# Nine users of one PSUM bank moved to other fills of a causal attention, and two heads' score products alternated in a differential one

## The chip, the cores and the metric

The kernel runs on one core of a Trainium2 chip. Its engines are TensorE (PE, matrix products; PEld is its weight load), VectorE (DVE), ScalarE (ACT), GpSimd (POOL) and SyncE (SP, which issues the DMAs). Each works through its own queue in order, and they wait for each other by semaphores. The metric is device time in microseconds; three runs of the kernel before took 2973.28, 2976.36 and 2980.1 us.

## The reference

Eight sequences of 512 tokens with 256 features go through two layers. Each layer is an attention and a mixture of experts, each with its input added back and a layer norm:

```python
x = _layernorm(x + _L0_attn_ref(x, ...), axis=-1)
x = _layernorm(x + _L0_ffn_ref(x, ...), axis=-1)
x = _layernorm(x + _L1_attn_ref(x, ...), axis=-1)
x = _layernorm(x + _L1_ffn_ref(x, ...), axis=-1)
```

The change touches the two attentions. The first is differential: four heads of 64 (two pairs), rotary embedding on q and k, and per pair the difference of two softmaxes.

```python
scores = jnp.einsum('bhtd,bhsd->bhts', q, k) / SCALING      # SCALING = 128 ** -0.5
probs = jax.nn.softmax(scores, axis=-1).reshape(b, H, 2, t, t)
diff = probs[:, :, 0] - lam * probs[:, :, 1]
attn = jnp.einsum('bhts,bhsd->bhtd', diff, v)               # then rms norm, weight, wout
```

The second is causal, with 16 heads of 16 features; after it the router of the last experts takes a softmax over 64 logits and keeps the top eight.

```python
scores = jnp.where(causal, jnp.einsum('bhqd,bhkd->bhqk', q, k) / np.sqrt(HEAD_DIM), -jnp.inf)
out = jnp.einsum('bhqk,bhkd->bhqd', jax.nn.softmax(scores, axis=-1), v)
```

## The kernel before

Four stages follow each other: the first attention (0 to 455 us of the profiled execution), the experts of layer 0 (to 1167), the second attention with its router (to 1797.3, and a tail to 1848.2), and the experts of layer 1 (to 2977.8). Products that need full precision are made of three: each operand is split into a high and a low part, and high·high, low·high and high·low are added in PSUM. PSUM has eight banks of 128x512 numbers.

**The first attention.** A batch is eight units u: a pair of heads and a quarter of 128 queries. For each unit TensorE makes the scores of the two heads (`scores`, products at L215) from rows 0 to 63 and rows 64 to 127 of q and k, three products a head, into two banks. VectorE takes both heads' negated row maxima in one instruction (L431) and multiplies them by the scale into a bias (L434). ScalarE's exponential reads the bank with that bias and the scale and adds up its rows. VectorE then forms, one unit behind, a reciprocal (L440), a coefficient (L442) and the difference of the two (L447); TensorE transposes the difference (L277) and ScalarE copies it. The query weights come first in `w_raw`, which ScalarE rounds to the high part (L361).

**The second attention** (`attend_and_route`, L1228). The 16 heads of a batch are four groups, one group a step p (0 to 3), and a step is 12 fills f: four heads by three widths of causal tile. All engines walk the same grid of batch, step and fill, each in its own queue. `over_batches` (L1313) runs batches 0 and 1, a loop over 2 to 6, batch 7, two more steps in which only the last two groups are weighed, and an end, `after()`. In a fill TensorE makes scores (L1471, banks 0 to 2), whose row maxima VectorE takes (L1829); the same scores transposed (L1484, banks 3 to 5), to which the row of peaks has been added as one more row of q and k, so that ScalarE's exponential (L1709) needs no other operand; and, two steps behind, weighs the values of an earlier group (L1506, bank 6) after GpSimd has masked them (L1974, L1977).

Everything else of a batch goes through bank 7, called SHARED, one user after the other, at places that `shared_bank` on TensorE writes out by step and fill:

- `peak_rows` (L1491): row maxima of a group transposed into a row; ScalarE's `copy_peaks` (L1715) copies it, SyncE's `row_of_peaks` stores and loads it into the stacks of q and k.
- `project` (L1516): four products of the next batch, q and k in two halves; VectorE's `products` (L1815) multiplies them with the rotary table, GpSimd's `rotate` adds, ScalarE's `high_part` and VectorE's `low_part` split, SyncE's `store_part` stores them and `load_stack` loads the stacks.
- `values` (L1523) and `values_T` (L1529): the values, copied by ScalarE, transposed and copied again.
- `outputs` (L1537): the output projection of the batch before, two query tiles at a time, behind `normalised` (L1845), which needs the sums packed (`pack`), inverted (`reciprocals`) and spread (`store_recip`, `spread_recip`); then `sums` (L1849) and `results`, the layer norm.
- `transposed` (L1545), `route_T`, `logits_back`, `comb_T` (L1566): x transposed, its logits, the logits by token, and at last the shares of the router by expert. Their readers are `low_results` (L1862), `copy_logits_T`, `shift` (L1877 to L1879), `exponentials`, `shares` (L1884 to L1894) and `copy_comb_T`; `store_share` sends the result to memory.

A user of the bank waits for the reader of the one before, for instance

```python
if f == 4 and more:
    wait(pe, s.peaks_copied, group(b, 0))
    project(b + 1, 0, 0, SHARED)
```

The other engines have the matching places in their own `step`.

Of the kernel before, what the change touches and what calls it, by code (L numbers as in the profile page):

```python
# [8 lines left out]
ALU = mybir.AluOpType  # L9
# [5 lines left out]
P = 128  # L15
# [118 lines left out]
def differential_attention(nc, keep, x_dram, xT_dram, w_dram, rope_dram, lam_dram, subln_dram, ident_dram):  # L134


    with ExitStack() as ctx:
        def sb(name, shape, dt=F32):
# [24 lines left out]
        bias = sb("bias", [P, UN, 2])  # L163
# [19 lines left out]
            rounded w_lo proj_ready proj_read rotated high_ready low_ready v_ready v_copied scores_ready max_ready bias_ready exp_done recip_ready coef_ready  # L183
# [21 lines left out]
        def _(pe):  # L205
            def scores(b, u):
                pair, qt = divmod(u, QT)
                if u >= 2:
                    pe.wait_ge(s.exp_done, 2 * (UN * b + u - 1))
                for m in range(2):  # L210
                    head = 2 * pair + m
                    rows = slice(HALF * (head % 2), HALF * (head % 2) + HALF)
                    q, k = (rows, head // 2, slice(P * qt, P * qt + P)), (rows, 2 + head // 2)
                    for n, (a, x) in enumerate(split_products(high[q], low[q], high[k], low[k])):
                        last = nc.tensor.matmul(ps[:, 2 * (u % 2) + m, :], a, x, start=n == 0, stop=n == 2)  # L215
                last.then_inc(s.scores_ready, 1)
# [130 lines left out]
        def _(act):  # L347
# [74 lines left out]
        def _(dve):  # L422
# [5 lines left out]
            def biases(b, u):  # L428
# [4 lines left out]
                dve.wait_ge(s.max_ready, UN * b + u + 1)  # L433
                nc.vector.tensor_scalar(bias[:, u, :], neg_max[:, u, :], SCALE0, None, ALU.mult).then_inc(s.bias_ready, 1)  # L434
# [793 lines left out]
def attend_and_route(nc, keep, ident, router_dram, share_dram, columns, w_dram, wo_dram, rope_dram, ident_dram, mask_dram,  # L1228
# [14 lines left out]
    with ExitStack() as ctx:  # L1243
# [86 lines left out]
        def _(sp):  # L1330
# [87 lines left out]
            def step(b, p, scored, weighed, last, more, routed):  # L1418
                if routed and p == 2:
                    store_share(b - 2)  # L1420
# [12 lines left out]
                if more and p == 1:  # L1433
                    store_part(b + 1, 1)
                if done:
                    spread_recip(*done)
                if more and p == 2:
                    store_part(b + 1, 2)
                    store_part(b + 1, 3)
                if p == 3 and last:  # L1440
                    keep_result(b - 1)
# [18 lines left out]
        def _(pe):  # L1460
# [71 lines left out]
            def outputs(b, pair):  # L1532
                pe.wait_ge(s.attn_ready, 2 * (b + 1))
                for t in range(2):
                    at = P * (2 * pair + t)
                    for c in range(G // 2):
                        last = nc.tensor.matmul(ps[:, SHARED, D * t:D * t + D], attnT[:, c, at:at + P], wo[:, c, :],  # L1537
                                                start=c == 0, stop=c == G // 2 - 1)
                last.then_inc(s.y_ready, 1)
# [29 lines left out]
            def shared_bank(b, p, f, scored, last, more, routed):  # L1569

                if p == 0:
                    if f == 0 and routed:
                        logits_back(b - 2)
                    if f == 2 and routed:
                        pe.wait_ge(s.l_copied, b - 1)
                    if f == 2 and last:
                        peak_rows(b - 1, 3)
                    if f == 4 and more:
                        wait(pe, s.peaks_copied, group(b, 0))
                        project(b + 1, 0, 0, SHARED)  # L1580
                    if f == 7 and more:
                        pe.wait_ge(s.proj_read, 4 * b + 5)
                        project(b + 1, 0, 1, SHARED)
                    if f == 10 and scored:
                        if more:
                            pe.wait_ge(s.proj_read, 4 * b + 6)
                        else:
# [564 lines left out]
```

## Time and profile before

| | |
|---|---|
| median of three runs | 2976.36 us (2973.28 to 2980.1) |
| profiled execution, and its span | 2979.52 us, 2977.8 us |
| PE, DVE, ACT, POOL busy over the span | 2528.8, 1663.1, 1211.3, 635.3 us |
| first attention | 0 to 455 us |
| experts of layer 0 | 455 to 1167 us |
| second attention and router | 1167 to 1797.3 us |
| experts of layer 1, which the change leaves alone | 1848.2 to 2977.8 us |

All durations below are read from the one profiled execution. The page's strip of forty slices shows the stages and TensorE's granted clock in tenths of full speed (9 is nine tenths or more, 2.4 GHz being full):

```profile
PE   7788774799999994877777774999999999999997
PEclk9789896899999995877777776999999999999998
```

A matrix engine that is busy in 75% of the time at a clock of 0.78 has two losses, and they are told apart by a table of windows: busy time, clock and idle time by batch. What it waited for is in the grouped waits, and where in the timeline.

### The profile page before, as it was taken

How to read it: one execution, taken by the hardware profiler on the slowest of the kernel's cores; microseconds unless marked ns; L12 is line 12 of the kernel's file. 1: busy time of each engine (PE TensorE's matmuls, PEld its weight loads, DVE VectorE, ACT ScalarE, POOL GpSimd, SP SyncE). 2: the span in 40 equal slices, each digit the busy share in tenths (PEclk: the TensorE clock that was granted, in tenths of full speed). 3: DMA queues.
4: the chain of work that ended last, by engine and by line, in shares of the span. 5: the costliest groups of instructions: out<-in, count | busy, mean ns of one | idle time of the engine just before them, and what ended most of it. 6: DMA issues, size and time to landing. Idle time of an engine off the chain costs nothing. (4 is left out here: it accounts for less than half of the span.)

```text
span 2977.8 us, 42785 instructions
## 1 busy us (share of the span) xinstructions
PE 2528.8 (85%) x11856; PEld 1885.7 (63%) x11856; DVE 1663.1 (56%) x3822; ACT 1211.3 (41%) x2415; POOL 635.3 (21%) x785
## 2 busy tenths in 40 slices
PE   7788774799999994877777774999999999999997
PEld 5556553587878772443343333888788878887886
DVE  6776764466666765765555652444454454445444
ACT  3443441354545551543434442344333333333332
POOL 1112110000000001322222321333233323333332
PEclk9789896899999995877777776999999999999998
DMA  2000001654545444433334412433344334343332
GB/s 109 8 14 7 7 0 24 140 144 115 145 115 144 111 113 113 121 105 89 99 97 108 110 49 60 114 111 111 96 123 114 114 88 130 112 115 103 111 111 76
DMA packets 117342, 281.15 MB, mean 94 GB/s; under 512 B 23336, under 2 KB 24360, under 8 KB 116600
## 3 DMA queue, kind: packets, MB, share of 16 engines
q1 hardware_dynamic: 117240, 280.01, 35.2%
q8 instruction: 38, 0.62, 0.1%
q14 instruction: 64, 0.52, 0.1%
HBM read 237.19 MB, written 34.11 MB: 91 GB/s over the span
## 5 line engine op out<-in xcount | busy, mean ns | idle before, releaser
L1208 POOL TENSOR_TENSOR moe1e_scaled<-moe1e_silu,moe1e_share 128x512 f32<-128x512 f32 x256 | 332.2, 1297 | 717.7 <-ACT moe1e_silu L1069 717.7
L1116 DVE TENSOR_TENSOR moe1e_act<-ps,moe1e_scaled 128x512 f32<-128x512 f32 x264 | 182.5, 691 | 493.5 <-POOL moe1e_scaled L1208 493.5
L971 PE MATMUL ps<-xT_high,moe1e_guh 128*128 128x512 f32 (+1 forms) x1056 | 413.0, 391 | 17.9 <-DVE moe1e_gul L1103 16.6
L971 PE MATMUL ps<-xT_high,moe1e_gul 128*128 128x512 f32 (+1 forms) x1056 | 411.5, 390 | 0.0
L971 PE MATMUL ps<-xT_low,moe1e_guh 128*128 128x512 f32 (+1 forms) x1056 | 411.4, 390 | 0.0
L1085 ACT CAST moe1e_acth<-moe1e_act 128x512 fp32r<-128x512 f32 x264 | 164.1, 621 | 478.6 <-DVE moe1e_act L1116 478.6
L1829 DVE CUSTOM_DVE_ANT_0 ps<-ps,c_causal 128x384 f32<-128x384 f32 (+3 forms) x512 | 241.2, 513 | 190.0 <-PE ps L1471 183.8
L1709 ACT ACTIVATE c_probs<-ps 128x512 f32<-128x512 f32 (+1 forms) x384 | 193.3, 525 | 320.0 <-PE ps L1484 318.7
L971 PEld LDWEIGHTS ps<-xT_high,moe1e_guh 128*128 128x128 f32 x1056 | 198.6, 188 | 63.2 <-issue 19.0
L1069 ACT ACTIVATE moe1e_silu<-ps 128x512 f32<-128x512 f32 x264 | 157.9, 598 | 193.2 <-PE ps L971 193.2
L1126 DVE TENSOR_TENSOR moe1e_actl<-moe1e_act,moe1e_acth 128x512 fp32r<-128x512 f32 x264 | 181.8, 689 | 95.1 <-ACT moe1e_acth L1085 94.8
L971 PEld LDWEIGHTS ps<-xT_high,moe1e_gul 128*128 128x128 f32 x1056 | 198.5, 188 | 41.6
L971 PEld LDWEIGHTS ps<-xT_low,moe1e_guh 128*128 128x128 f32 x1056 | 198.7, 188 | 41.0
L984 PE MATMUL ps<-moe1e_acth,moe1e_dh 128*128 128x512 f32 x528 | 207.1, 392 | 9.8 <-DVE moe1e_z L1133 8.4
L984 PE MATMUL ps<-moe1e_actl,moe1e_dh 128*128 128x512 f32 x528 | 206.7, 392 | 0.0
L984 PE MATMUL ps<-moe1e_acth,moe1e_dl 128*128 128x512 f32 x528 | 206.6, 391 | 0.0
L1471 PE MATMUL ps<-c_k_stack,c_q_stack 48*128 48x384 f32 (+3 forms) x512 | 165.1, 420 | 45.4 <-DMA c_k_stack<-parts 21.9
L1471 PEld LDWEIGHTS ps<-c_k_stack,c_q_stack 48*128 48x128 f32 x512 | 95.2, 223 | 162.2 <-issue 96.3
L1126 DVE TENSOR_TENSOR moe0e_actl<-moe0e_act,moe0e_acth 128x512 fp32r<-128x512 f32 x192 | 137.8, 717 | 78.4 <-ACT moe0e_acth L1085 74.9
L1121 DVE TENSOR_TENSOR moe0e_act<-moe0e_silu,moe0e_share 128x512 f32<-128x512 f32 x184 | 127.1, 691 | 97.2 <-ACT moe0e_silu L1069 77.9
L971 PE MATMUL ps<-xT_high,moe0e_guh 128*128 (+1 forms) x384 | 153.5, 400 | 32.4 <-DVE moe0e_gul L1103 30.8
L1085 ACT CAST moe0e_acth<-moe0e_act 128x512 fp32r<-128x512 f32 x192 | 119.2, 621 | 119.7 <-DVE moe0e_act L1121 118.8
(255 smaller groups left out, 5128.0 us busy)
## 6 DMA issues: line engine op xcount, KB each, us to landing
moe1e_share<-share SPq DMA_DIRECT2D x256, 256.0 KB, 3.8
moe1e_raw<-in_units SPq DMA_DIRECT2D x128, 384.0 KB, 3.0
moe0e_share<-share SPq DMA_DIRECT2D x92, 512.0 KB
moe0e_raw<-in_units SPq DMA_DIRECT2D x92, 256.0 KB, 3.8
parts<-c_high SPq DMA_DIRECT2D x64, 256.0 KB, 3.3
c_q_stack<-parts SPq DMA_DIRECT2D x64, 192.0 KB, 3.5
c_k_stack<-parts SPq DMA_DIRECT2D x64, 192.0 KB, 4.3
parts<-c_low SPq DMA_DIRECT2D x32, 256.0 KB, 3.2
```

The lines of the kernel that those rows point to most:

```text
L971: last = nc.tensor.matmul(ps[:, 2 * h + part, :], a, x[:, c, ds(blk * BLOCK + h * T, T)], start=c == 0 and n == 0, stop=c == DC - 1 and n ...
L984: last = nc.tensor.matmul(ps[:, 4 + 2 * c + h, :], a, x, start=i == 0 and n == 0, stop=i == U - 1 and n == 2)
L1069: nc.scalar.activation(silu[:, h, :], ps[:, 2 * h, :], ACT.Silu).then_inc(s.silu_ready, 1)
L1085: nc.scalar.copy(acth[:, k, h, :], act_all[:, k, h, :]).then_inc(s.act_hi, 1)
L1116: nc.vector.tensor_tensor(act_all[:, k, h, :], ps[:, 2 * h + 1, :], scaled[:, h, :], ALU.mult)\
L1121: nc.vector.tensor_tensor(act_all[:, k, h, :], silu[:, h, :], shares[:, T * h:T * h + T], ALU.mult)\
L1126: nc.vector.tensor_tensor(actl[:, k, h, :], act_all[:, k, h, :], acth[:, k, h, :].bitcast(F32), ALU.subtract)\
L1208: nc.gpsimd.tensor_tensor(scaled[:, h, :], silu[:, h, :], shares[:, T * h:T * h + T], ALU.mult)\
L1471: return nc.tensor.matmul(ps[:, f % 3, col:col + P * (qt + 1)], q_stack[row:row + 3 * HD, j, P * qt:P * qt + P], k_stack[row:row + 3 * HD, ...
L1709: nc.scalar.activation(probs[:, (g + n) % 2, i ^ 1, 0:SIZE[n]], ps[:, 3 + f % 3, 0:SIZE[n]], ACT.Exp, scale=SCALE1).then_inc(s.exp_done, 1)
L1829: last = nc.vector.tensor_tensor_reduce(out=ps[:, f % 3, col:col + width], in0=ps[:, f % 3, col:col + width], in1=causal[:, T - width:T], ...
```

## The change

In the first attention the scale moves into the query weights, which ScalarE multiplies once at the start, so that the bias multiply goes and the exponentials wait for the maxima alone; and the order of the six score products of a unit changes from three of one head and three of the other to one of each in turn. In the second attention nothing is added; the users of the shared bank stand at other fills, the output projection one query tile at a time, and their readers and the DMAs move with them. The diff's core:

```diff
@@ first attention, TensorE
-                for m in range(2):
-                    head = 2 * pair + m
...
+                for n in range(3):
+                    for m in range(2):
+                        a, x = products[m][n]
                         last = nc.tensor.matmul(ps[:, 2 * (u % 2) + m, :], a, x, start=n == 0, stop=n == 2)
@@ first attention, ScalarE
+                if piece.start == 0:
+                    nc.scalar.activation(w_raw[:, piece, :, :], w_raw[:, piece, :, :], ACT.Copy, scale=SCALE0)\
+                        .then_inc(s.scaled, 1)
+                    act.wait_ge(s.scaled, 1)
                 nc.scalar.copy(wh[:, piece, :, :], w_raw[:, piece, :, :]).then_inc(s.rounded, 1)
...
-                    act.wait_ge(s.bias_ready, UN * b + u + 1)
+                    act.wait_ge(s.max_ready, UN * b + u + 1)
...
-                                             bias=bias[:, u, m:m + 1], scale=SCALE0,
+                                             bias=neg_max[:, u, m:m + 1], scale=1.0,
@@ first attention, VectorE
-                dve.wait_ge(s.max_ready, UN * b + u + 1)
-                nc.vector.tensor_scalar(bias[:, u, :], neg_max[:, u, :], SCALE0, None, ALU.mult).then_inc(s.bias_ready, 1)
@@ second attention, SyncE
-                if routed and p == 2:
-                    store_share(b - 2)
+                if routed and p == 0:
+                    keep_result(b - 2)
...
-                if more and p == 1:
-                    store_part(b + 1, 0)
+                if routed and p == 2:
+                    store_share(b - 2)
...
+                if more and p in (1, 2):
+                    store_part(b + 1, 2 * p - 2)
+                    store_part(b + 1, 2 * p - 1)
@@ second attention, VectorE
+                    if more and (p, f) in ((0, 11), (1, 4)):
+                        products(b + 1, 0, p, SHARED)
...
+                    if routed and p == 2 and f == 0:
+                        shares(b - 2)
-                    if routed and p == 0 and f == 9:
-                        shares(b - 2)
...
-                        if p == 2 and f == 9:
+                        if p == 3 and f == 0:
                             normalised(b - 1, 1)
...
             def after():
+                shares(B - 2)
```

The places on TensorE, by step.fill, before and after (a batch behind where the users are of an earlier batch):

| user of bank 7 | before | after |
|---|---|---|
| `peak_rows`, last group and groups 0 to 2 | 0.2, 1.2, 2.2, 3.2 | 0.1, 1.1, 2.1, 3.1 |
| `project`, four products | 0.4, 0.7, 1.4, 1.7 | 0.11, 1.3, 1.10, 2.3 |
| `values`, first and second half | 0.10, 2.4 | 1.7, 2.7 |
| `values_T` | 1.0, 2.6 | 1.8, 2.9 |
| `outputs`, then `output` | pairs at 2.10, 3.0 | single tiles at 3.3, 3.4, 3.6, 3.7 |
| `transposed` | 3.5, 3.7 | 0.3, 0.6 of the next batch |
| `route_T` | 3.10 | 0.9 of the next batch |
| `logits_back` | 0.0 | 1.5 |
| `comb_T` | 1.10 | 2.5 |

The readers follow: `low_results` 0.4 and 0.7 (before 3.7, 3.9), `copy_logits_T` 0.9 (3.11), `shift` 1.6 (0.1), `exponentials` 1.10 (0.3), `copy_comb_T` 2.5 (1.11), the copies of the values 1.7, 1.9, 2.8, 2.10 (0.11, 1.0, 2.5, 2.7), `sums` 3.5 and 3.8 (2.11, 3.1), `results` 3.11 (3.4), `rotate` in fills 5 and 6 of steps 1 and 2 (10 and 11 of steps 0 and 1), `high_part` in fills 7 and 8 (0 and 1) and `low_part` in fills 8 and 9 (1 and 2) of steps 1 and 2, `reciprocals` in fill 6 (5). `copy_peaks` stays in fill 2 and the first `normalised` at 1.3.

TensorE's queue in the first attention, the score products of one unit and what follows (`a_high` and `a_low` are the parts of q and k). Before:

```order
L215 MATMUL ps<-a_high 128x512
L215 MATMUL ps<-a_low,a_high 128x512
L215 MATMUL ps<-a_high,a_low 128x512
L215 MATMUL ps<-a_high 128x512
L215 MATMUL ps<-a_low,a_high 128x512
L215 MATMUL ps<-a_high,a_low 128x512
L277 MATMUL ps<-a_ident,a_diff 128x128 x4
```

After:

```order
L217 MATMUL ps<-a_high 128x512 x2
L217 MATMUL ps<-a_low,a_high 128x512 x2
L217 MATMUL ps<-a_high,a_low 128x512 x2
L279 MATMUL ps<-a_ident,a_diff 128x128 x4
L217 MATMUL ps<-a_high 128x512 x2
```

The six products of a unit stand in the same place; the second head's have moved between the first head's.

TensorE's queue in the second attention's loop, where the output projection stands (`c_wo` with `c_attnT`) between the scores of two kinds. Before, from the last fills of step 2:

```order
L1471 MATMUL ps<-c_k_stack,c_q_stack 128x256
L1484 MATMUL ps<-c_q_stack,c_k_stack 128x256
L1506 MATMUL ps<-c_probs,c_v 32x128 x4
L1537 MATMUL ps<-c_wo,c_attnT 128x256 x4
L84 REGISTER_ALU
L1471 MATMUL ps<-c_k_stack,c_q_stack 128x256
L1484 MATMUL ps<-c_q_stack,c_k_stack 128x256
L84 REGISTER_ALU
L1471 MATMUL ps<-c_k_stack,c_q_stack 128x512
L1484 MATMUL ps<-c_q_stack,c_k_stack 128x512
L1625 REGISTER_ALU
L1537 MATMUL ps<-c_wo,c_attnT 128x256 x4
```

After, from fill 3 of step 3:

```order
L1471 MATMUL ps<-c_k_stack,c_q_stack 128x512
L1484 MATMUL ps<-c_q_stack,c_k_stack 128x512
L1645 REGISTER_ALU
L1535 MATMUL ps<-c_wo,c_attnT 128x256 x2
L84 REGISTER_ALU
L1471 MATMUL ps<-c_k_stack,c_q_stack 128x384
L1484 MATMUL ps<-c_q_stack,c_k_stack 128x384
L1471 MATMUL ps<-c_k_stack,c_q_stack 128x128
L1484 MATMUL ps<-c_q_stack,c_k_stack 128x128
L1535 MATMUL ps<-c_wo,c_attnT 128x256 x2
```

The projection's eight products have moved from two places that end step 2 and begin step 3 to four places of two products in step 3.

SyncE's queue in step 2 of the loop (`share` is the router's result in memory, `c_moved` and `c_attnT` are packed, `recips` and `c_spread` the sums' way). Before:

```order
L1407 DMA share<-c_vT 66x512
L1380 DMA c_moved<-c_weighed 128x1x16
L1384 DMA c_attnT<-c_weighed 64x512
L89 REGISTER_ALU
L1367 ISA
L1367 DMA peaks<-c_peaks 4x512
L89 REGISTER_ALU
L1371 DMA c_q_stack<-peaks 1x2x512
L1371 ISA
L1371 DMA c_q_stack<-peaks 1x2x512
L1388 DMA recips<-c_recip 128x16
L1398 DMA c_spread<-recips 64x1x512
```

After:

```order
L1384 DMA c_moved<-c_weighed 128x1x16
L1388 DMA c_attnT<-c_weighed 64x512
L89 REGISTER_ALU
L1371 ISA
L1371 DMA peaks<-c_peaks 4x512
L89 REGISTER_ALU
L1375 DMA c_q_stack<-peaks 1x2x512
L1375 ISA
L1375 DMA c_q_stack<-peaks 1x2x512
L1411 ISA
L1411 DMA share<-c_vT 66x512
L1392 DMA recips<-c_recip 128x16
```

The store of the share has moved from ahead of the packed group to behind the row of peaks.

## Rows read from the trace of the kernel before

**Rows 1.** Windows: the two attentions; from:to, length, each engine's busy us (instructions).

```profile
core 0: us, PE busy (x) PEld busy (x) DVE busy (x) ACT busy (x) POOL busy (x), PEclk, DMA share, GB/s
0.00:455.00 455.00, 355.82 (x1656) 246.50 (x1656) 319.37 (x634) 182.16 (x411) 78.82 (x65) 0.88 0.07 24
1167.00:1797.30 630.30, 475.43 (x2762) 252.75 (x2762) 385.63 (x1413) 262.57 (x548) 178.28 (x425) 0.78 0.36 96
```

**Rows 2.** Windows of the second attention: batch 1, batches 2 to 6, batch 7, weighed-only steps.

```profile
1222.85:1299.60 76.75, 58.95 (x350) 31.20 (x348) 46.25 (x162) 32.34 (x66) 22.91 (x55) 0.77 0.42 107
1299.60:1705.40 405.80, 302.47 (x1774) 162.61 (x1772) 253.33 (x915) 167.57 (x350) 117.00 (x270) 0.79 0.38 101
1705.40:1773.90 68.50, 51.72 (x333) 26.61 (x331) 42.97 (x171) 30.83 (x66) 17.35 (x50) 0.80 0.26 63
1773.90:1797.30 23.40, 18.63 (x110) 7.89 (x108) 5.83 (x26) 13.41 (x30) 7.75 (x24) 0.70 0.08 25
```

**Rows 3.** Windows: two single steps.

```profile
1211.40:1222.85 11.45, 8.44 (x70) 3.81 (x70) 8.01 (x35) 6.48 (x14) 4.20 (x13) 0.87 0.37 86
1721.80:1733.30 11.50, 8.57 (x78) 4.30 (x78) 8.51 (x34) 7.49 (x16) 4.32 (x12) 1.00 0.41 85
```

**Rows 4.** TensorE's grouped waits in batch 4: total us, times, longest us.

```profile
PE ps L1537 <- DVE c_attnT L1845: 4.0, 1, 4.0
PE ps L1491 <- DVE c_shifted L1879: 3.3, 1, 3.3
PE ps L1471 <- DVE c_row_max L1829: 2.9, 2, 2.0
PE ps L1545 <- DVE xT_low L1862: 1.9, 1, 1.9
PE ps L1545 <- DVE c_prod L127: 1.5, 1, 1.5
PE ps L1523 <- ACT c_peaks L1715: 1.2, 1, 1.2
PE ps L1537 <- DVE c_prod L1849: 0.9, 1, 0.9
...
PE ps L1566 <- DVE c_prod L1815: 0.3, 1, 0.3
```

**Rows 5.** Timeline of VectorE, batch 4: the shares; start, length, instruction.

```profile
1478.58 0.60 DVE L1884 MAX8 c_top<-c_expd 128x8 f32<-128x64 f32 x4
...
1483.18 0.20 DVE L1894 RECIPROCAL c_comb<-c_gates 128x8 f32<-128x8 f32 x1
```

**Rows 6.** Timeline of TensorE, batch 4: one transposition of x; wait in brackets.

```profile
1531.34 1.08 PE L1545 MATMUL ps<-moe_ident,c_prod 128*128 128x128 f32 x4 [1.54 <-DVE c_prod L127]
```

**Rows 7.** Timeline of SyncE's DMA issues: batch 4, and the end.

```profile
1515.70 0.56 SPq L1348 DMA_DIRECT2D parts<-c_low  x1
1519.70 0.89 SPq L1361 DMA_DIRECT2D c_q_stack<-parts  x2
...
1529.75 1.52 SPq L1371 DMA_DIRECT2D c_q_stack<-peaks  x2
...
1800.66 0.55 SPq L1380 DMA_DIRECT2D c_moved<-c_weighed  x1
```

**Rows 8.** Timelines of VectorE, then TensorE, in the first attention.

```profile
200.78 1.21 DVE L431 TENSOR_REDUCE a_neg_max<-ps 128x2 f32<-128x1024 f32 x1
202.03 0.17 DVE L434 TENSOR_SCALAR a_bias<-a_neg_max 128x2 f32<-128x2 f32 x1
202.13 0.16 DVE L440 RECIPROCAL a_recip<-a_rowsum 128x1 f32<-128x1 f32 x1
...
206.20 1.22 DVE L431 TENSOR_REDUCE a_neg_max<-ps 128x2 f32<-128x1024 f32 x1 [0.28 <-PE ps L215]
...
204.49 0.80 PE L215 MATMUL ps<-a_high 64*128 64x512 f32 x2
...
205.51 0.63 PE L215 MATMUL ps<-a_high,a_low 64*128 64x512 f32 x2
```

**Rows 9.** Timeline of ScalarE at the start: the first weights' rounding.

```profile
6.33 1.05 ACT L361 CAST a_wh<-a_diffT 128x1024 fp32r<-128x1024 f32 x1 [0.37 <-DMA a_diffT<-in_w_attn]
```

More of the change, by code:

```diff
@@ L1530, in values_T, with output @@
                 last.then_inc(s.vT_ready, 1)
-            def outputs(b, pair):
+            def output(b, qt):
                 pe.wait_ge(s.attn_ready, 2 * (b + 1))
[L1534 to L1539, printed above, removed]
+                for c in range(G // 2):
+                    last = nc.tensor.matmul(ps[:, SHARED, D * (qt % 2):D * (qt % 2) + D], attnT[:, c, P * qt:P * qt + P],
+                                            wo[:, c, :], start=c == 0, stop=c == G // 2 - 1)
+                if qt % 2:
+                    last.then_inc(s.y_ready, 1)
             def transposed(b, i):
@@ L1571, in shared_bank @@
                 if p == 0:
[L1572 to L1576, printed above, removed]
-                        peak_rows(b - 1, 3)
-                    if f == 4 and more:
-                        wait(pe, s.peaks_copied, group(b, 0))
-                        project(b + 1, 0, 0, SHARED)
-                    if f == 7 and more:
-                        pe.wait_ge(s.proj_read, 4 * b + 5)
+                    if f == 1 and last:
+                        if routed:
+                            pe.wait_ge(s.z_ready, QT * (b - 1))
+                        peak_rows(b - 1, 3)
@@ new lines, in shared_bank @@
+                    if f == 3 and routed:
+                        pe.wait_ge(s.peaks_copied, group(b, 0))
+                        transposed(b - 2, 0)
+                    if f == 6 and routed:
+                        pe.wait_ge(s.xT_lo, 2 * b - 3)
+                        transposed(b - 2, 1)
+                    if f == 9 and routed:
+                        route_T(b - 2)
+                    if f == 11 and more:
+                        if routed:
+                            pe.wait_ge(s.lt_copied, b - 1)
+                        else:
+                            wait(pe, s.peaks_copied, group(b, 0))
+                        project(b + 1, 0, 0, SHARED)
+                elif p == 1:
+                    if f == 1 and scored:
+                        if more:
+                            pe.wait_ge(s.proj_read, 4 * b + 5)
+                        else:
+                            pe.wait_ge(s.lt_copied, b - 1)
+                        peak_rows(b, 0)
+                    if f == 3 and more:
+                        pe.wait_ge(s.peaks_copied, group(b, 1))
@@ L1598, in shared_bank @@
                         project(b + 1, 1, 0, SHARED)
-                    if f == 7 and more:
-                        pe.wait_ge(s.proj_read, 4 * b + 7)
+                elif p == 2:
+                    if f == 1:
+                        if more:
+                            pe.wait_ge(s.proj_read, 4 * b + 7)
+                        else:
+                            pe.wait_ge(s.v_copied, 2 * b + 1)
+                        peak_rows(b, 1)
+                    if f == 3 and more:
+                        pe.wait_ge(s.peaks_copied, group(b, 2))
@@ L1601, in shared_bank @@
                         project(b + 1, 1, 1, SHARED)
-                    if f == 10 and routed:
+                    if f == 5 and routed:
                         if more:
@@ L1679, in after @@
                 weigh(B - 1, G - 1, 2)
+                pe.wait_ge(s.l_copied, B - 1)
+                comb_T(B - 2)
                 pe.wait_ge(s.combT_copied, B - 1)
-                for i in range(2):
-                    if i:
+                for qt in range(QT):
+                    if qt == 2:
                         pe.wait_ge(s.z_ready, QT * (B - 1) + 2)
-                    outputs(B - 1, i)
+                    output(B - 1, qt)
                 pe.wait_ge(s.z_ready, QT * B)
@@ L1983, in step @@
                         mask_fill(*weighed, f)
-                    if last and p == 3 and f == 3:
+                    if last and p == 3 and f == 9:
                         norm_rstd_pool(nc, pool, s, nb, QT, b - 1)
-                    if more and p < 2 and f >= 10:
-                        rotate(b + 1, 2 * p + f - 10)
+                    if more and p in (1, 2) and f in (5, 6):
+                        rotate(b + 1, 2 * (p - 1) + f - 5)
             def before():
```

135 lines of the change are left out of this document (59 added, 76 removed).

## Prediction

> **What bounds the kernel now.** I read the busy time by stage first [rows 1]. The first attention keeps TensorE busy for 356 us of 455 and VectorE for 319. The second attention has TensorE busy for 475 of 630 us at a mean granted clock of 0.78, and no other engine comes near that.
>
> Next I cut the second attention into its batches [rows 2]. A batch of the steady stretch (numbers 2 to 6) takes 405.80/5 = 81.2 us, of which TensorE is idle for (405.80 − 302.47)/5 = 20.7, while VectorE is busy for 50.7 and ScalarE for 33.5. No engine is full: TensorE works at 0.79 and then waits. So I split a period T into work W, counted at full clock, and idle time: T = W/c + idle, c the mean clock. W is 302.47 × 0.79/5 = 47.8 us; the same product gives 45.4 for batch 1 and 41.4 for batch 7. Two single steps show what could be [rows 3]: TensorE is busy for 8.44 of 11.45 us at clock 0.87 and for 8.57 of 11.50 at 1.00, and no gap in them is long.
>
> Third, what TensorE waits for, in batch 4 alone. Its gaps add up to 20.2 us, in fifteen groups of which the first six, the seventh and the last are shown [rows 4]. Most come from one tile: the shared PSUM bank, which nine kinds of result use in turn, TensorE waiting before each until the reader of the one before is done. The largest are 4.0 us ahead of the output projection, 3.3 ahead of the row of peaks that stands behind the logits, and 1.5 and 1.9 ahead of the two transposes of x.
>
> **The change in the second attention.** No instruction of TensorE is added, so W stays. Each use of the shared bank moves to another fill, mostly two fills apart, with its reader in the fill between. I go through the gaps of batch 4 and say what each becomes.
>
> The output projection (4.0) stood one fill behind the normalisation it needs. The second half of that now stands at VectorE's first fill of step 3 and the first tile of output at fill 3; the reciprocal that starts the chain through SyncE moves by only one fill, so that chain has two more to run in: 0.3 left. The transposes of x (1.5 and 1.9) stood behind the normalised result and behind a low part. That result is now made in the last fill of step 3 and the first transpose comes four fills later; the second comes three behind the first: 0.3 each.
>
> What stays: logits, shift and the next user keep a distance of two fills (fills 5 to 7 of step 1, before 0 to 2 of step 0). The 3.3 shrinks only where VectorE is less late there; I take 1.8, bounds 0 and 3.3. The routing shares are a chain on VectorE from 1478.58 to 1483.38, 4.8 us [rows 5], and 2.0 of the 2.9 waited for row maxima stands right behind them. It moves as a whole and holds up maxima wherever it stands: 2.0. The nine smaller groups, from 0.9 down to 0.3, make up the other 5.4 of the 20.2. Those behind the sums get a fill more and those behind masks and values stay: 3.3 of the nine.
>
> What is new: four waits a batch for the copied row of peaks, with the row written at fill 1 and the next user at fill 3, and ScalarE's copy still in fill 2. Before, one of them cost 1.2 and the others nothing; I take 0.75 each, 3.0, bounds 0 and 4.8. The rotary products have two fills where they had three in two of four places. Their waits are among the nine, 0.3 to 0.5; I take 2.5 for all, bounds 1.2 (as now) and three times the 2.0 behind the shares, 6. Sum: 0.3 + 0.6 + 1.8 + 2.0 + 3.3 + 3.0 + 2.5 = 13.5, between 12 and 18.
>
> The clock was 0.79 with TensorE busy 75% of the time and gaps of 2 to 4 us. With gaps of 2 us at most I take 0.85, nearly half way from 0.79 to the mean of the two single steps, 0.935. Bounds 0.79 and 0.90.
>
> So a steady batch becomes 47.8/0.85 + 13.5 = 69.7, five of them −57.3. Batch 1 has no routing, idle 17.8 now, 11 then: 45.4/0.85 + 11 = 64.4 for 76.75: −12.3. Batch 7 projects nothing, idle 16.8 now, 11 then: 59.7 for 68.5: −8.8. Batch 0 has neither outputs nor routing: 0. Together −78.4.
>
> Given back behind the last batch: the transposes, the routing product and the logits of batch 6 leave batch 7 for the two steps that only weigh. Four transposes were 1.08 [rows 6] and there are eight; with their waits I take +4. The end then begins with the shares of batch 6, 4.8 us, and TensorE's transposes of their result; SyncE stores that share ahead of packing the last group, which before was issued at 1800.66 [rows 7]. The chain is some 6 us, part of it beside the last weighing: +3, bounds 0 and 6.
>
> SyncE moves three things. The peaks go out ahead of the stored share in step 2. The four stores of the next batch's parts move behind the reciprocals, and last in the queue they wait for the low parts, now at VectorE's fills 8 and 9 instead of 1 and 2. Behind the last store stand the loads of the stacks, the next pack and the row of peaks. Before, these ran from the last part's issue at 1515.70 over the stacks at 1519.70 to the row of peaks at 1529.75, whose issue took 1.52 [rows 7]: 15.6 us, a wait of the pack in it. From fill 9 of step 2 to the next step's need of its first row is some 15 to 18 us. It just fits; I cost it at nothing, and 2 us a batch if it does not.
>
> **The change in the first attention.** On VectorE a unit is maximum, bias, reciprocal, coefficient, difference [rows 8]. The reciprocal starts 1.35 us behind the maximum (200.78, 202.13), 0.07 before the bias ends. Without the bias it starts as much before the maximum's end, 1.21 − 0.07 = 1.14 behind: 0.21 less. In three of eight units VectorE waits for TensorE all the same (0.28 at 206.20), so 0.8 us for each of seven batches and 1.2 for batch 0: −6.8, bounds −13 and 0. Scaling the query weights is one ScalarE pass over 128x1024 at the start, where the cast of that size took 1.05 [rows 9], ahead of TensorE's first product: +1.1. Net −5.7.
>
> The alternation of heads I cost at nothing, by the rows: the two heads' products already start in pairs, the first at 204.49 and the last at 205.51, though the program issues three of one head and then three of the other, and the maximum that needs all six starts at 206.20, 1.7 us after the first. The Trainium skill ("TensorE: Matmul & The Clock Gate", The mechanism) says otherwise: "MATMULs are pc-monotone in start AND end — strict FIFO, no reordering". By that rule six products would now run one after the other, and alternating them would halve their time. The trace disagrees in the unit shown; whether it does so everywhere is rival A.
>
> Sum: −78.4 + 4 + 3 − 5.7 = −77.1. The profiled execution took 2979.52, so 2902.4; the median of the runs is 2976.36, so **2899**.
>
> **The rivals.** A: the pairs in the rows are not what TensorE does everywhere, and elsewhere six products run one by one. Pairs start (205.51 − 204.49)/2 = 0.51 us apart; six single products at that spacing take 3.1 us, alternated half. Where TensorE is late, two of eight units, 1.5 us would go: 16 units, −24, so 2875. For it: 0.28 us is waited behind scores. Against it: 1.7 us for all six. Chance 0.05.
>
> B: the waits only change place. TensorE's readers on VectorE and ScalarE come no earlier, every wait that went comes back ahead of the next user, idle stays at 20.7 and the clock at 0.79; the +7 at the end and the −5.7 nearly cancel: 2978. For it: logits, shift and next user keep their distance, and the shares their length. Against it: VectorE has 50.7 us of work in 81.2, and the largest wait, 4.0, gets two fills more. Chance 0.08.
>
> C, the slower side: the gaps, now many and short instead of few and long, keep TensorE at its lower clock level for longer. At c = 0.65 a steady batch takes 47.8/0.65 + 13.5 = 87.0, so +29 for five, +4 for batch 1 and +6 for batch 7, +7 at the end and −5.7: about +41, 3017. It decides below c = 0.71, where the batches together give back just what the rest of the sum costs them. For it: the two steps that only weigh run at 0.70 with TensorE busy 80% of the time [rows 2]. Against it: a step at 75% with short gaps had 1.00 [rows 3]. Chance 0.08.
>
> **How the numbers follow.** My forecast has 0.79, A 0.05, B 0.08, C 0.08. With c = 0.90 and idle 12 a steady batch takes 65.1 and all seven save 110; with the first attention's best and nothing lost at the end the time is 2854. With c = 0.79 and idle 18 it takes 78.5, the seven save 19, and the time is 2958. This is the forecast's own range. The range 2850 to 2955 holds A and nearly all of it, and leaves out B and C with a little more, 0.2. A measurement of this kernel tells 0.2%, some 6 us, from no change. Faster: A, nearly all of the forecast, and a quarter of B: 0.84. Within 0.2%: the rest of B and a little of the forecast's upper end, 0.07. Slower: C and a little of B: 0.09.
>
> **What would show it.** Right: a steady batch of 65 to 75 us; no wait over 2.5 us ahead of an output projection; waits behind the peaks of about 0.7 us, four in a batch; clock near 0.85; 1.14 us between maximum and reciprocal in the first attention, and score pairs at the same spacing. Wrong: idle time in a steady batch still near 20, a clock under 0.75, or stacks and peaks landing after the fill that needs them.

## The result, and the profile after

The changed kernel takes 2952.86 us (median of six runs, 2946.11 to 2961.46), the kernel before 2973.61 beside it (six runs, 2971.26 to 2980.1). The ratio is 0.9928, with an interval from 0.9912 to 0.9944: faster by some 21 us, where the prediction said 77. The time lies just inside the range of 2850 to 2955, and far from 2899.

The stages say where the 21 us came from. The second attention's first score product starts at 1167.4 us (1166.9 before), so the first attention and the experts behind it gave nothing. From there to its last transposed score the second attention takes 602.8 us where it took 630.3, and all of the gain lies there. (The two profiled executions, 2979.52 and 2953.4 us, lie 26 us apart, so stages read from them add up to that and not to 21.) The windows of the changed kernel, in the columns of [rows 2] and for the same stretches: batch 1, batches 2 to 6, batch 7, the two steps that only weigh.

```profile
1222.92:1291.13 68.21, 56.76 (x333) 28.63 (x334) 44.83 (x162) 31.81 (x65) 24.05 (x55) 0.78 0.42 111
1291.13:1673.31 382.18, 301.06 (x1770) 155.53 (x1771) 247.84 (x913) 169.78 (x350) 118.76 (x269) 0.81 0.42 107
1673.30:1743.00 69.70, 56.88 (x330) 27.93 (x331) 43.93 (x175) 32.00 (x66) 18.09 (x52) 0.70 0.26 62
1743.00:1770.30 27.30, 22.82 (x118) 9.89 (x118) 3.41 (x8) 14.13 (x31) 7.21 (x23) 0.63 0.15 46
```

A steady batch fell from 81.2 to 382.18/5 = 76.4 us and its idle time from 20.7 to 16.2. The clock is 0.81, not the 0.85 of the forecast. TensorE's grouped waits in batch 4, as in [rows 4], have new names at the top:

```profile
PE ps L1471 <- DMA c_q_stack<-peaks: 2.7, 1, 2.7
PE ps L1471 <- DVE c_row_max L1845: 2.2, 2, 1.4
PE ps L1523 <- DVE c_shifted L1895: 2.0, 1, 2.0
PE ps L1516 <- ACT c_peaks L1730: 1.9, 2, 1.0
```

The 4.0 ahead of the output projection is gone, and the transposes wait 0.8 and nothing. First now stands a wait that the prediction had costed at nothing: for the row of peaks, at the first fill of the batch. SyncE's issues at the end of batch 4, TensorE's first score of batch 5, and the longest of SyncE's own waits that is for an engine, show what made it late.

```profile
1508.73 0.88 SPq L1365 DMA_DIRECT2D c_q_stack<-parts  x2
...
1510.78 0.64 SPq L1384 DMA_DIRECT2D c_moved<-c_weighed  x1
1513.87 0.54 SPq L1388 DMA_DIRECT2D c_attnT<-c_weighed  x1
1514.74 0.31 SPq L1371 DMA_DIRECT2D peaks<-c_peaks  x1
1516.73 1.52 SPq L1375 DMA_DIRECT2D c_q_stack<-peaks  x2
...
1519.69 0.77 PE L1471 MATMUL ps<-c_k_stack,c_q_stack 48*128 48x512 f32 x1 [2.86 <-DMA c_q_stack<-peaks]
...
SPq L90 <- PE ps L1535: 2.3, 1, 2.3
```

Between 1511.4 and 1513.87 SyncE waits: the copy into `c_attnT` may start only when the output projection that runs in this step, that of the batch before, has read the tile (`y_ready` in `pack`; L1535 is that projection), and its last products have moved to fill 7 of step 3. The row of peaks stands behind that copy.

### The profile page after: what moved, and what is told of

It is laid out like the page before. It is cut to its first block and busy times, and to the rows that moved or that the text cites. A ratio compares the mean times of both kernels' runs of the same rounds, so it can differ in the third digit from the quotient of the medians.

```text
span 2951.7 us, 42753 instructions
## 1 busy us (share of the span) xinstructions
PE 2541.8 (86%) x11856; PEld 1879.8 (64%) x11856; DVE 1643.1 (56%) x3758; ACT 1215.4 (41%) x2416; POOL 639.2 (22%) x785
## 5 line engine op out<-in xcount | busy, mean ns | idle before, releaser
L975 PEld LDWEIGHTS ps<-xT_high,moe1e_gul 128*128 128x128 f32 x1056 | 198.8, 188 | 41.4
L1471 PE MATMUL ps<-c_k_stack,c_q_stack 48*128 48x384 f32 (+3 forms) x512 | 172.6, 436 | 57.4 <-DMA c_k_stack<-parts 22.6
L1484 PE MATMUL ps<-c_q_stack,c_k_stack 49*128 49x128 f32 (+3 forms) x512 | 170.7, 435 | 4.6 <-DMA c_q_stack<-peaks 3.6
```

What stands on the lines that cost most here:

```text
L975: last = nc.tensor.matmul(ps[:, 2 * h + part, :], a, x[:, c, ds(blk * BLOCK + h * T, T)], start=c == 0 and n == 0, stop=c == DC - 1 and n ...
L1471: return nc.tensor.matmul(ps[:, f % 3, col:col + P * (qt + 1)], q_stack[row:row + 3 * HD, j, P * qt:P * qt + P], k_stack[row:row + 3 * HD, ...
L1484: return nc.tensor.matmul(ps[:, 3 + f % 3, col:col + T - P * kt], k_stack[rows, j, P * kt:P * kt + P], q_stack[rows, j, P * kt:T], start=T ...
```

## The experiments

Where a length of the second attention is given, it runs from its first score product to its last transposed one.

**1. Each half of the change alone.** The diff is cut at `attend_and_route`; each kernel keeps one side.

> The first attention's part alone, the second attention as before. Theory 1 (the clock eats it): units are 0.21 us shorter, but every second batch has its projections at the lower clock level, so that two batches take the 109.2 us of before; with a start that is 2.7 us later and an end 2 us earlier the time is within 3 us of before. Theory 2 (the prediction's sum holds and something later took it back): about 6 us less than before.

Measured: 2952.54 us (four runs, 2947.82 to 2956.26), ratio 0.9912 (0.9891 to 0.9934).

> The second attention's part alone, the first attention as before. Theory 1: it carries the whole gain, 20 to 26 us less than before. Theory 2: the first attention's part gives some 6 us of the 21 measured, so this kernel gains about 15.

Measured: 2956.88 us (2951.49 to 2962.54), ratio 0.9930 (0.9906 to 0.9954).

Each half alone gives the whole gain, and both together give it once. The second run is what Theory 1 said, the first fits neither theory: the first attention gave nothing, as Theory 1 said, and the second attention starts at 1167.2. Yet its code, unchanged, then takes 603.6 us and not 630.3.

**2. Is it only that the run starts a little differently?** ScalarE passes idly over the query weights at the start, one, three or six times (here three):

```diff
+                    for i in range(3):
+                        nc.scalar.activation(w_raw[:, piece, :, :], w_raw[:, piece, :, :], ACT.Copy, scale=1.0)\
+                            .then_inc(s.delayed, 1)
+                        act.wait_ge(s.delayed, i + 1)
```

> The kernel before with one idle pass of ScalarE over the query weights (times 1.0) ahead of their rounding; nothing else differs, the work is 1 us longer. Theory 1 (TensorE's clock falls at other places when a run starts a little differently, and the kernel before sits in a bad one): the second attention takes 600 to 610 us and not 630, the whole is 20 us less than before, with the first attention's length unchanged. Theory 2 (the scale, the bias or the alternation of the first attention is what helped the second): within 5 us of before, second attention 630 us.

> The kernel before with three such idle passes, 3 us of work more. Theory 1: the second attention takes anything between 600 and 632 us, and not the same as with one pass or six. Theory 2: 630 us, the whole 3 us more than before.

> The kernel before with six such idle passes, 6 us of work more. Theory 1: as with three, the second attention between 600 and 632 us. Theory 2: 630 us, the whole 6 us more than before.

> The changed kernel with three idle passes more, 3 us of work. Theory 1: its second attention has fewer long gaps and differs less: 595 to 608 us where it took 603, so 2945 to 2962 in all. Theory 2: 603 us, the whole 3 us more than the changed kernel.

Measured: 2979.55, 2980.07 and 2984.32 us, ratios 1.001 (0.9996 to 1.0023), 1.0006 (0.9989 to 1.0022) and 1.0016 (1.0003 to 1.003), the second attention at 622.4, 624.3 and 624.7 us; the changed kernel with three passes 2958.36, ratio 0.9927 (0.9907 to 0.9946), second attention 606.1. The old loop does not come near 604 in any of them: Theory 1 falls. What helped lies in the half that was left in.

**3. Where VectorE's loop lies in its program.** The traces of the kernel before and of the first half alone run the same code in the second attention, so they can be laid side by side at the start of batch 4. TensorE's score of fill 0 and VectorE's maximum of it, first of the kernel before, then of `e1_first`:

```profile
1460.22 0.40 PE L1471 MATMUL ps<-c_k_stack,c_q_stack 48*128 48x512 f32 x1
...
1463.97 0.70 DVE L1829 CUSTOM_DVE_ANT_0 ps<-ps,c_causal 128x512 f32<-128x512 f32 x1 [2.91 <-PE ps L1471]
```

```profile
1452.38 0.39 PE L1475 MATMUL ps<-c_k_stack,c_q_stack 48*128 48x512 f32 x1
...
1453.41 0.70 DVE L1833 CUSTOM_DVE_ANT_0 ps<-ps,c_causal 128x512 f32<-128x512 f32 x1 [0.18 <-issue]
```

The maximum comes 3.75 us behind the start of its score in the kernel before and 1.03 in `e1_first`, though the score took 0.4. The releaser named in the first row, TensorE, had been done for three microseconds. The view of the DMA queues tells what VectorE waited for. From batch 3 to 6 the kernel before shows this line for a queue that brings instructions:

```profile
q14 instruction: 20, 0.16, 0.2%
```

That is 20 blocks of 8 KB, five in each of four passes; the first of batch 4 comes between 1461 and 1462 us, while VectorE stands still (1461.05 to 1463.97). In `e1_first` and in the changed kernel that line is missing for the same batches: the loop runs without a load. The first half takes 24 bias multiplies out of VectorE's program (eight units, written out for batch 0, the loop and the last batch), so the second attention's loop lies 24 instructions earlier. Padding VectorE's program alone, with 85 writes of one column ahead of the loop, tests that:

```diff
+                for i in range(85):
+                    nc.vector.memset(pad[:, i:i + 1], 0.0)
                 nc.vector.memset(nb.power[:], -0.5).then_inc(s.consts_set, 1)
```

> The kernel before, with 85 memsets of one column more on VectorE ahead of the second attention; nothing else differs, they cost up to 5 us once. What they change is where VectorE's loop over batches 2 to 6 lies in its program. Theory 1 (the program's position: in the kernel before, five 8 KB blocks of instructions are loaded again in each pass of the loop, and VectorE stands still for 2.9 us at the loop's start; in the kernel with only the first attention changed none are): no loads between batches 3 and 6, the steady batch 75 to 79 us and not 82, the second attention 600 to 610 us, the whole 15 to 25 us less than before. Theory 2 (the first attention's arithmetic or order helped the second): loads or not, 630 us, the whole as before or up to 5 us more.

> The changed kernel with 38 such memsets, which should put its loop back where it lies as badly as in the kernel before. Theory 1: five loads in each pass again; the stall of VectorE falls in the time in which TensorE waits 2.7 to 3.1 us for the row of peaks, as it did with the second attention's part alone, so the second attention stays at 598 to 606 us and the whole within 8 us of the changed kernel. Rival: the stall adds to that wait, four times 3 us and the clock's share, 12 to 25 us more.

> The kernel before with the order of the score products alternated and nothing else. Theory 1: pairs were formed before, so nothing changes: within 4 us of before, first attention's batches 54.6 us, and the loads stay since VectorE's program is the same. Rival (one product after the other, halved by alternating): 16 units with TensorE late, 1.5 us each, 24 us less than before.

Measured: `k1_before_pad` 2962.38 us (two runs), ratio 0.9947 (0.9926 to 0.9968). The second attention begins 10 us late, at 1177.2, where up to 5 were expected, but takes 605.0 us, with no load from batch 3 to 6. `k2_after_pad`, with 38 writes, has its 20 blocks again and takes 2947.81 us (two runs, 2939.90 and 2955.73), ratio 0.9898 (0.9861 to 0.9935), second attention 602.3. `e_alt` takes 2978.95 us, ratio 1.0004 (0.9992 to 1.0017): alternating the heads changes nothing, and the 20 blocks stay. VectorE's maximum of fill 0 in batch 4 of `k1_before_pad`, and the same of `k2_after_pad`:

```profile
1461.66 0.70 DVE L1830 CUSTOM_DVE_ANT_0 ps<-ps,c_causal 128x512 f32<-128x512 f32 x1 [0.20 <-issue]
```

```profile
1446.95 0.70 DVE L1846 CUSTOM_DVE_ANT_0 ps<-ps,c_causal 128x512 f32<-128x512 f32 x1 [1.74 <-issue]
```

So the position of a loop in its program is worth 20 us over the five steady batches of the old arrangement, and 17 to 27 over its second attention (622.4 to 630.3 us against 603.6 and 605.0), without any change of what it computes; in the new one it is worth nothing, though the stall still stands in VectorE's queue. A steady batch in the four cases:

| | loads in each pass | no loads |
|---|---|---|
| old arrangement | 81.2 us (before) | 77.2 us (`e1_first`), 77.1 (`k1_before_pad`) |
| new arrangement | 76.2 us (`k2_after_pad`), 77.1 (`e2_second`) | 76.4 us (changed kernel) |

The Trainium skill ("Runtime: NRT & Kernel Launch", Instruction fetch mechanics) has the rule: "A taken branch whose target isn't in the current 2-page window forces a DMA fetch of the target page before execution can continue". The traces agree: with the 20 blocks goes the stall at the loop's start, 2.91 us in the row of the kernel before, and without them it is 0.18 and 0.20 us; the blocks counted here were 8 KB each.

**4. The two new waits.** In `e3_peaks` SyncE issues the row of peaks ahead of the copy that waits for the projection; in `e4_copy` ScalarE copies the row one fill earlier:

```diff
                 sp.dma_start(moved[:], weighed[1:P:2 * HD, :]).then_inc(s.sums_moved, 16)
+                if g == 0:
+                    row_of_peaks(b, 2)
```

```diff
-                    if f == 2 and p and scored:
+                    if f == 1 and p and scored:
                         copy_peaks(b, p - 1)
```

> The changed kernel, but in step 3 SyncE issues the row of peaks of group 2 between the two copies of the packed group, ahead of the one that waits for the last tile of output. Theory 1: the wait of 2.7 to 3.1 us for that row at the first fill of each batch was the gap behind which TensorE ran at its lower level for 10 to 16 us; with it gone, the row maxima end a shorter gap there (1 to 2 us), the clock of step 0 rises above 0.6, and each of six batches gets 3 to 8 us shorter: 20 to 45 us less than the changed kernel. Theory 2: only the wait itself matters and the row maxima end it 1 us earlier: 5 to 8 us less, with the clock as it was. Theory 3: the copy that is now behind the peaks delays the packed group, and the reciprocals hold VectorE: no gain.

Measured: 2945.36 us, ratio 0.9882 (0.9863 to 0.9900). That is 7 us less than the changed kernel by the times and 14 by the ratios, since the kernel before took 2979.12 us beside this run and 2973.61 beside the changed kernel: Theory 2 in kind, its size between 7 and 14. The wait for the row is gone, and the row maxima end a gap of 2.0 us in its place: in batch 4 they are waited for 4.5 us where it was 2.2, and a steady batch still idles 16.0 us where it was 16.2. On VectorE these maxima stand behind the sums and statistics of the layer norm (1517.71 to 1519.74 us in this run), which the change moved to the end of step 3 as well (`sums` at 3.8, before at 3.1).

> The changed kernel, but ScalarE copies the row of peaks behind its exponential of fill 1 and not of fill 2. Theory 1: the four waits of 0.8 to 0.95 us a batch behind that copy go, 3.4 us in each of seven batches, 20 to 25 us less than the changed kernel, and SyncE gets the row earlier as well. Theory 2: the copy waits for TensorE on ScalarE, holds up the exponentials behind it, and the gap comes back at the masked probabilities: within 6 us of the changed kernel. Theory 3: fewer gaps change only where the clock falls, and the time moves by less than the waits that go.

Measured: 2917.95 us (2913.49 to 2931.13), ratio 0.9810 (0.9781 to 0.9839), 35 less than the changed kernel by times and ratios alike, more than Theory 1 expected, and the fastest of all. The waits behind the copy are gone. Batches 2 to 6 of `e3_peaks` and of `e4_copy`:

```profile
1293.89:1669.88 375.99, 295.98 (x1771) 153.61 (x1772) 248.90 (x916) 169.83 (x350) 120.32 (x271) 0.82 0.43 108
```

```profile
1285.51:1642.49 356.98, 286.96 (x1771) 148.77 (x1772) 248.16 (x909) 169.37 (x350) 117.75 (x268) 0.84 0.45 114
```

With the copy earlier a steady batch takes 71.4 us, of it 14.0 idle, at clock 0.84: about what the prediction had forecast for the change itself. Of the 5.0 us that it is shorter than the changed kernel's, 2.2 are idle time and 2.8 are shorter busy time, most of it by the clock.

> Both edits of e3_peaks and e4_copy on the changed kernel. Theory 1 (the gaps add up): at each batch's first fill the wait of 1.8 us for the row of peaks goes, held at 1.4 by the row maxima, so 0.4 us and its clock in each of six batches: 2905 to 2917. Theory 2: the copy that moves behind the peaks holds up the reciprocals as before: 2918 to 2930.

Measured: 2926.46 us, ratio 0.9832 (0.9810 to 0.9854): not less than `e4_copy`. Behind the earlier copy the order in SyncE's queue brings nothing.

**5. Does the wait at the batch's start cost the clock?** Behind the wait of 2.65 us that ends at 1441.40 (batch 4) the changed kernel runs at the lower of TensorE's two levels for 16 us, though it is busy for 14.5 of them; in batch 3 it is 8 us or a little more (0.50 from 1369.8 to 1377.8, 0.87 in the next 8):

```profile
1441.40:1457.40 16.00, 14.49 (x68) 6.85 (x69) 9.40 (x35) 7.26 (x14) 3.78 (x12) 0.50 0.42 103
```

Idle products into a bank that the next scores overwrite fill the wait:

```diff
+                    if scored and weighed and p == 0 and f == 0:
+                        wait(pe, s.exp_done, fill(weighed[0], weighed[1], f) - 2)
+                        for _ in range(20):
+                            nc.tensor.matmul(ps[:, 3, 0:2 * P], wh[:, 0, 0, 0:P], wh[:, 0, 0, :], start=True, stop=True)
```

> The changed kernel with 20 idle products (128x256, into a bank that the next scores overwrite) at the first fill of every batch, ahead of TensorE's wait of 2 to 3 us for the row of peaks and the row maxima: about 2.4 us of work at full clock inside the wait. Theory 1 (the low level in step 0, 0.50 for 8 to 16 us behind that wait, comes from the wait): step 0 runs at 1.0 up to the next long wait, each of six batches is 3 to 7 us shorter though TensorE does more, 2915 to 2935 in all. Theory 2 (the level falls for another reason, as the load over a longer stretch): step 0 still at 0.5, the time as the changed kernel's 2953 or 5 us more.

> The kernel with the copy of the peaks one fill earlier (e4_copy, 2918) with 12 such idle products at the same place. Theory 1: its wait there is 1.4 to 1.8 us and its clock 0.84; with the wait filled the clock rises to 0.86 to 0.90, 2 to 4 us a batch: 2895 to 2908. Theory 2: no change or up to 6 us more.

> The kernel with the copy of the peaks one fill earlier, with 38 memsets ahead of the second attention that move VectorE's loop to where five blocks of instructions are loaded in each pass. Theory 1 (the stall of VectorE at the loop's start costs nothing as long as nothing in fills 0 to 2 of step 0 waits for VectorE): within 5 us of 2918. Rival (in the changed kernel the stall was hidden by the wait for the row of peaks alone, which is shorter here): 2 us in each of four passes and the clock's share, 8 to 15 us more than 2918.

Measured: `g1_fill` 2950.23 us, ratio 0.9898 (0.9881 to 0.9914): 3 us less than the changed kernel by the times, 9 by the ratios, whose intervals touch, and in neither the 18 or more of Theory 1. `g2_copy_fill` 2922.74, ratio 0.9807 (0.9790 to 0.9823), no different from `e4_copy`. Three stretches of batch 4 of `g1_fill`, traced in a run of 2959.87 us, the first of them its start:

```profile
1446.70:1454.70 8.00, 6.70 (x56) 3.59 (x56) 5.77 (x21) 6.34 (x13) 2.39 (x7) 1.00 0.72 154
1458.70:1466.70 8.00, 7.43 (x26) 4.05 (x28) 2.20 (x10) 1.31 (x3) 0.58 (x2) 0.50 0.23 59
1510.70:1518.70 8.00, 8.00 (x36) 4.06 (x35) 4.33 (x19) 2.10 (x4) 1.22 (x3) 0.66 0.47 99
```

The wait did bring the lower level: filled, the start runs at 1.00. But the level then falls 12 us later, behind the next wait (3.1 us for the low part of x), and this batch is as long as ever, 78.65 us (78.30 in the changed kernel). In these rows Theory 1 was right on the cause and wrong on the gain.

`k3_e4_pad` takes 2939.60 us, ratio 0.9861 (0.9845 to 0.9878), 22 more than `e4_copy` (15 by the ratios), with its 20 blocks loaded: the rival. Its maximum of fill 0 stands 3.78 us behind "issue" in batch 4, TensorE waits for it, and a steady batch is 76.3 us again:

```profile
1444.72 0.79 PE L1472 MATMUL ps<-c_k_stack,c_q_stack 48*128 48x512 f32 x1 [2.69 <-DVE c_row_max L1846]
```

The new arrangement does not bear the stall in general. In `k2_after_pad` the stall is 1.74 us and lies behind TensorE's wait of 2.9 for the row of peaks, while TensorE works through the half-speed stretch that follows, and from 1444 to 1460 us TensorE waits for no row maximum. Why the stall is longer in the one than in the other no run shows.

## Why the prediction was right or wrong

Of the 51 us by which the profiled executions missed the sum of −77.1, the five steady batches are 33, batches 1 and 7 are 14 and the first attention is 6; the end and what is left give 3 back.

**The first step that failed is the clock.** It was to rise from 0.79 to 0.85 because the long gaps go. It is 0.81 in the steady batches, 0.78 in batch 1 and 0.70 in batch 7. The work of a steady batch, busy time times clock, reads 301.06 × 0.81/5 = 48.8 us after, and 0.81 instead of 0.85 makes it 2.8 us longer (60.2 and 57.4); that it reads 48.8 and not 47.8 is another 1.2. Batches 1 and 7 end 3.8 and 10 us above their forecast, and there too it is the clock: busy time is 56.9 us in batch 7, where 41.4/0.85 = 48.7 was forecast. Experiment 5 shows, for the rows of batch 4, why fewer gaps did not buy clock: the level fell behind one of the waits that are left, and when that one was filled, behind the next. Why it is as low as 0.70 in batch 7 no run shows. `e4_copy`, with 2.2 us less idle time a batch, does reach 0.84.

**The second is SyncE's queue, costed at nothing.** The prediction followed the four stores to the row of peaks, found that "it just fits", and gave 2 us a batch if not. It took the pack's wait as it was before, and overlooked that its copy waits for the output projection, whose last tile the change itself moved from fill 0 to fill 7 of step 3. The wait is 2.7 us in batch 4, as much as lies between 13.5 idle, as predicted, and 16.2. It is not a price of SyncE's order alone: in `e3_peaks`, without it, the row maxima that the change has also made late end the gap, and 16.0 stay. The other large terms of that sum held: 2.0 (predicted 1.8) for the shift, 2.2 (2.0) for the row maxima, 2.8 (2.5) for the products; the four waits behind the copied peaks measured 3.6 (3.0) in three groups. But these last were no price that had to be paid: one fill earlier on ScalarE they are gone, with 35 us.

**The third is a wait misread.** The 3.3 us ahead of the row of peaks [rows 4] was put down to the chain of logits, shift and next user. The better part of it was VectorE's stall of 2.9 us at the loop's start. Without the loads the same wait, same code, is 1.09 us. First the kernel before, then `e1_first`, batch 4:

```profile
1466.53 1.01 PE L1491 MATMUL ps<-moe_ident,c_row_max 128*4 128x128 f32 x4 [3.28 <-DVE c_shifted L1879]
...
1456.50 0.60 PE L1495 MATMUL ps<-moe_ident,c_row_max 128*4 128x128 f32 x4 [1.09 <-DVE c_shifted L1883]
```

The prediction looked for what moves the shift; the rows to read were those of VectorE ahead of it and of the instruction queue.

**So the credit is shared.** Of the 27 us that the second attention lost, either half of the change is enough: the shorter program takes away the stall, the new places take away what waited for it. Against the old loop without loads (603.6 and 605.0 us) the new one gains nothing that these traces can tell: it takes 602.8 us in the changed kernel and 606.1 in `p3_after`, both without loads. Idle time falls from 19.2 (`e1_first`) to 16.2 a batch, and lower clock, the end and batch 7 take it back. In the whole time it is the same: the first half alone has ratio 0.9912, both halves 0.9928, and the intervals overlap. That the time fell inside the stated range is therefore luck: the gain that carried it there is not the one that was added up, and against the old loop without loads no gain is left.

**The first attention.** The step from maximum to reciprocal is 1.14 us, as predicted (201.30 behind 200.16), and the pairs are unchanged (starts at 203.65, 204.24 and 204.66 us, before at 204.49, 205.09 and 205.51):

```profile
200.16 1.22 DVE L437 TENSOR_REDUCE a_neg_max<-ps 128x2 f32<-128x1024 f32 x1
201.30 0.15 DVE L444 RECIPROCAL a_recip<-a_rowsum 128x1 f32<-128x1 f32 x1
```

The forecast of 0.8 us a batch did not quite follow from its own terms, as 0.21 us in five units is 1.05. Of the two batches below the gain came in one only. Two batches of the kernel before, then the same two after:

```profile
190.30:244.90 54.60, 44.91 (x211) 31.12 (x208) 39.84 (x79) 22.36 (x51) 10.21 (x8) 0.84 0.03 10
244.90:299.50 54.60, 43.18 (x210) 30.19 (x208) 39.82 (x79) 22.36 (x51) 10.20 (x8) 0.91 0.03 10
```

```profile
190.10:243.90 53.80, 43.22 (x212) 30.06 (x208) 38.32 (x72) 22.33 (x51) 10.20 (x8) 0.90 0.03 10
243.90:299.30 55.40, 45.76 (x212) 31.27 (x208) 38.31 (x72) 22.33 (x51) 10.21 (x8) 0.85 0.03 9
```

Before, the clock already differed, 0.84 and 0.91, and both took 54.6 us. Now the batch with the lower clock is 0.8 longer and the other 0.8 shorter: the two take 109.2 us as ever. The start was 0.9 late at TensorE's first product (1.1 costed), but 2.7 at the first maximum, as the lower level lasts longer there. The term of −5.7 measured +0.5.

**The rest.** The end took 3.9 us more in the weighing steps (+4 predicted) and 52.2 where it took 50.9 behind them (+3 predicted). Rival A is settled by `e_alt`: the time is 1.0004 of before and the first attention's batches are 54.6 us, so TensorE formed the pairs from either order. Here the trace differs from the Trainium skill's strict order of products ("TensorE: Matmul & The Clock Gate", The mechanism), and the measurement decides: of three products of one head and three of the other, each of the second head's starts beside one of the first's (three starts of two products each, at 204.49, 205.09 and 205.51). Nor would products that start in order all run one by one, as the prediction read it: the fourth could still start beside the third. Rival B, that the waits change place, was given 0.08 and is nearest to what a comparison without loads shows, though idle time did fall by 3.0 us a batch.

## What to carry to other kernels

A wait whose named releaser had long been done is not explained yet: look at the waiting engine's own start of the loop and at the instruction queue, and lay two kernels with the same code side by side. Before crediting a change of order, compare with the old code moved by a few padding instructions. And when a step is moved, follow every semaphore that its end raises: a DMA that waits for it, and what stands behind that DMA, moves too.

## What the runs showed of the hardware that was not expected

The loop on VectorE, where it lies badly in its program, loads five blocks of 8 KB in every pass, and the engine stands still for 1.7 to 3.8 us at the jump back (`k2_after_pad`, `k3_e4_pad`); with 24 instructions fewer or 85 more ahead of it, it runs from batch 3 to 6 without a single load. The lower level of TensorE's clock followed a wait of 2.65 us and lasted 16 us with the engine busy for 14.5 of them. Filling the wait with products kept the level up, and it fell behind the next wait. Products of two row tiles that were issued three and three started in pairs, as they did when issued in turn (ratio 1.0004).
